# A spiking layer's second-half guess in 32 segments of 8 tokens in place of 16 of 16

## The edit

Half B's R, K, V guess is cut into 32 segments of 8 tokens. Its steps fall from `2 * (16 + 16) - 1` = 63 to `2 * (16 + 8) - 1` = 47 instructions, each over 3 x 32 = 96 elements of a partition in place of 3 x 16 = 48. The lead-in of its input buffer grows from one column to two, and the count that TensorE waits for before its 18 products becomes 47 - 8 in place of 63 - 8. The number of alternating steps, which ends when the R, K, V guess ends, follows from that; the rest of the program is as it was.

```diff
-                     .rearrange("p (c r s) -> p c r s", c=RKV, r=seg) for e, seg in ((0, SHORT), (2, LONG))]
+                     .rearrange("p (c r s) -> p c r s", c=RKV, r=SHORT) for e in (0, 2)]
...
-        LEAD_A, LEAD_B = -(-WARM_RKV // SHORT), -(-WARM_RKV // LONG)
-        wide_a, wide_b = LEAD_A + HN // SHORT, LEAD_B + HN // LONG
-        rkv_steps = [x_pair[:, 0:RKV * SHORT * wide_a].rearrange("p (c r s) -> p c r s", c=RKV, r=SHORT),
-                     sb("rkv_steps_b", [P, RKV, LONG, wide_b])]
+        LEAD = -(-WARM_RKV // SHORT)
+        wide = LEAD + HN // SHORT
+        rkv_steps = [x_pair[:, 0:RKV * SHORT * wide].rearrange("p (c r s) -> p c r s", c=RKV, r=SHORT),
+                     sb("rkv_steps_b", [P, RKV, SHORT, wide])]
...
-            pe.wait_ge(of_half[B].chain, scan_steps(WARM_RKV, LONG) - 8)
+            pe.wait_ge(of_half[B].chain, scan_steps(WARM_RKV, SHORT) - 8)
             keep_warm(18)
             block_out(B)
...
-                activation(rkv_steps[B][:, k, :, 0:LEAD_B],
-                           rkv_in[:, k, end - LEAD_B * LONG:end].rearrange("p (s r) -> p r s", r=LONG), ACT.Copy)\
+                activation(rkv_steps[B][:, k, :, 0:LEAD],
+                           rkv_in[:, k, end - LEAD * SHORT:end].rearrange("p (s r) -> p r s", r=SHORT), ACT.Copy)\
...
-            rkv_b = rkv_segments(B, LONG)
+            rkv_b = rkv_segments(B, SHORT)
```

More of the change, by code:

```diff
@@ L829, in rkv_fill @@
                 to = of_half[h]
-                seg, lead = (SHORT, LEAD_A) if h == A else (LONG, LEAD_B)
                 for k, bank, ready in ((2, side0[:, 0:HN], 1), (0, side1[:, 0:HN], 2), (1, side1[:, HN:2 * HN], 2)):
                     act.wait_ge(to.rkv_ps, ready)
-                    activation(rkv_steps[h][:, k, :, lead:], bank.rearrange("p (s r) -> p r s", r=seg),
+                    activation(rkv_steps[h][:, k, :, LEAD:], bank.rearrange("p (s r) -> p r s", r=SHORT),
                                ACT.Identity, scale=HALF).then_inc(to.rkv_filled, 1)
             def rkv_copy(h, k):
-                seg, lead = (SHORT, LEAD_A) if h == A else (LONG, LEAD_B)
                 now = slice(WARM_RKV + h * HN, WARM_RKV + (h + 1) * HN)
                 act.wait_ge(of_half[h].rkv_filled, RKV)
-                activation(rkv_in[:, k, now].rearrange("p (s r) -> p s r", r=seg),
-                           rkv_steps[h][:, k, :, lead:].rearrange("p r s -> p s r"), ACT.Copy)\
+                activation(rkv_in[:, k, now].rearrange("p (s r) -> p s r", r=SHORT),
+                           rkv_steps[h][:, k, :, LEAD:].rearrange("p r s -> p s r"), ACT.Copy)\
                     .then_inc(of_half[h].rkv_copied, 1)
@@ L961, in _ @@
             pool.wait_ge(s.q_done, 1)
-            st.did(g.memset(rkv_steps[A][:, :, :, 0:LEAD_A], 0.0))
+            st.did(g.memset(rkv_steps[A][:, :, :, 0:LEAD], 0.0))
             st.settle()
@@ L1328, in segments @@
                         if layer is rkv:
-                            row, at = (i - warm) % seg, (LEAD_A if h == A else LEAD_B) + (i - warm) // seg
+                            row, at = (i - warm) % seg, LEAD + (i - warm) // seg
                             x_i = rkv_steps[h][:, c:d, row, at:at + count]
@@ L1366, in rkv_spikes @@
             def rkv_spikes(h):
-                seg = SHORT if h == A else LONG
                 for c in (1, 2, 0):
-                    v.tensor_scalar(rkv_spike[:, c, span(h)].rearrange("p (s r) -> p s r", r=seg),
+                    v.tensor_scalar(rkv_spike[:, c, span(h)].rearrange("p (s r) -> p s r", r=SHORT),
                                     rkv_guess[h][:, c].rearrange("p r s -> p s r"), V_TH, None, ALU.is_ge)\
```

## What the kernel has to compute

```python
def lif_step(v, x_t):
    v = v + (x_t - v) * 0.5
    s = spike(v - 1.0)          # 1 where v >= 1
    v = v * (1.0 - s)
    return (v, s)

def srwkv(x):                   # x: [B, T, D]
    R, K, V = x @ Wr.T, x @ Wk.T, x @ Wv.T
    def step(carry, inp):       # over the T tokens, carry starts at 0
        h, vr, vk, vv = carry
        vr, r = lif_step(vr, r_in)
        vk, k = lif_step(vk, k_in)
        vv, v = lif_step(vv, v_in)
        h = h * 0.9 + k * v
        y = r * h
        return ((h, vr, vk, vv), y)
    x1 = layernorm(x + y @ Wo.T) * ln1_g + ln1_b
    s1 = lif_scan(x1 @ W1.T + b1)
    ffn_out = lif_scan(s1 @ W2.T + b2)
    return layernorm(x1 + ffn_out) * ln2_g + ln2_b
```

## Where the time went without the edit

| What | Value |
|---|---|
| device time, three executions | 181.24, 194.67 and 195.1 us (median 194.67) |
| the profiled execution's own device time | 181.53 us |
| its span on the slowest core, from first to last instruction | 179.7 us (177.5 to 179.7 over the cores) |
| busy: TensorE matmuls | 146.7 us, 82% |
| busy: VectorE | 139.4 us, 78% |
| busy: ScalarE | 71.3 us, 40% |
| chain that ended last: TensorE / VectorE / issue | 50% / 30% / 6% |
| mean granted TensorE clock of that core | 0.924 |

### Profiler output for the unedited kernel

How to read it: one execution, slowest core, us unless ns; L and a number is a source line. 1 busy time by engine, 2 the same in 40 slices (tenths; PEclk the granted TensorE clock), 3 DMA queues, 4 the chain that set the end, 5 groups by cost and what they waited for, 6 DMA issues and landing times.

```text
span 179.7 us, 3083 instructions; the slowest of 8 cores (177.5 to 179.7 us)
## 1 busy us (share of the span) xinstructions
PE 146.7 (82%) x980; PEld 118.7 (66%) x980; DVE 139.4 (78%) x563; ACT 71.3 (40%) x198; POOL 27.1 (15%) x60
## 2 busy tenths in 40 slices
PE   7889998999999999880059592596899968699993
PEld 2557688999899985640015270235899766599993
DVE  2587778667689995889997869989978998457663
ACT  4398343333566642356002164103254434353330
POOL 4204475800200003310000300220000002200000
PEclk9999999999999999997557969659699999999999
DMA  6898100000000000000000000000000000010001
GB/s 97 252 347 310 66 2 0 5 0 0 0 4 2 0 0 4 0 0 0 2 0 0 0 0 0 5 4 2 0 4 0 0 2 5 0 29 0 4 0 29
DMA packets 2818, 5.27 MB, mean 29 GB/s; under 512 B 368, under 2 KB 1648, under 8 KB 2672
## 3 DMA queue, kind: packets, MB, share of 16 engines
q1 hardware_dynamic: 2800, 5.06, 9.4%
HBM read 4.80 MB, written 0.26 MB: 28 GB/s over the span
## 4 chain that ended last, share of the span: by engine, by line
PE 50%; DVE 30%; issue 6%; ACT 4%; DMA 3%; POOL 3%; POOLq 1%; SPq 1%; DVEq 0%; ACTq 0%
PE down_bank L452 13%; DVE seg_v L1348 5%; PE down_bank L339 5%; DVE warm_u L1338 3%; DMA attn_w<-in_attn_w 3%; PE up_b L327 3%; PE up_b L328 3%; PE up_b L329 3%; PE up_a L327 3%; PE up_a L328 3%; PE up_a L329 3%; PE side L475 3%; DVE experts_f L1338 2%; DVE mismatch L1383 2%; DVE experts_f L1378 2%
## 5 line engine op out<-in xcount | busy, mean ns | idle before, releaser
L339 PE MATMUL down_bank<-warmer 128*128 128x512 bf16 x79 | 25.4, 470 | 14.2 <-DVE experts_f L1338 11.4
L452 PE MATMUL down_bank<-down_w,hidden 128*128 128x128 f32 x240 | 32.9, 281 | 1.2 <-DVE acc L1289 0.9
L452 PEld LDWEIGHTS down_bank<-down_w,hidden 128*128 128x128 f32 x240 | 30.2, 196 | 1.8 <-issue 1.2
L339 PEld LDWEIGHTS down_bank<-warmer 128*128 128x128 bf16 x79 | 9.0, 117 | 26.5 <-DVE experts_f L1338 11.7
L743 ACT ACTIVATE silu<-up_a 128x256 f32<-128x256 f32 x32 | 12.3, 384 | 22.5 <-PE up_a L329 16.5
L327 PE MATMUL up_a<-x_hi,experts_lo 128*128 128x256 f32 x56 | 19.1, 342 | 0.8 <-DVE hidden L1269 0.8
L327 PE MATMUL up_b<-x_hi,experts_lo 128*128 128x256 f32 x64 | 18.4, 287 | 0.8 <-issue 0.5
L328 PE MATMUL up_b<-x_hi,experts_hi 128*128 128x256 f32 x64 | 18.0, 282 | 0.0
L1348 DVE SCALAR_TENSOR_TENSOR seg_v<-warm_u 128x64 f32<-128x64 f32 (+2 forms) x80 | 17.1, 224 | 1.1
L329 PE MATMUL up_b<-x_lo,experts_hi 128*128 128x256 f32 x64 | 17.9, 280 | 0.0
L1269 DVE TENSOR_TENSOR hidden<-silu,up_a 128x256 f32<-128x256 f32 x32 | 13.3, 417 | 5.5 <-ACT silu L743 5.5
(11 more groups left out here) (251 smaller groups left out, 296.4 us busy)
## 6 DMA issues: line engine op xcount, KB each, us to landing
experts_f<-in_experts SPq DMA_DIRECT2D x4, 512.0 KB, 10.0
down_w<-in_down SPq DMA_DIRECT2D x1, 1024.0 KB, 11.9
x_tok<-in_x SPq DMA_DIRECT2D x1, 256.0 KB, 2.7
attn_w<-in_attn_w SPq DMA_DIRECT2D x1, 256.0 KB, 5.9
rkvo_w<-in_rkvo SPq DMA_DIRECT2D x1, 256.0 KB, 9.8
lif_w<-in_lif_w SPq DMA_DIRECT2D x1, 256.0 KB, 10.6
lif_f<-in_lif_w SPq DMA_DIRECT2D x1, 256.0 KB, 12.0
out_x<-moe_out SPq DMA_DIRECT2D x2, 128.0 KB, 1.9
```

The lines of the kernel that those rows point to most:

```text
L339: mm(bank[:], warmer[:, 0:P], warmer[:], start=True, stop=True)
L452: last = mm(down_bank[:, at * C:(at + 1) * C], hidden[:, e % 2, c, j * P:(j + 1) * P], down_w[:, e, c], start=(c == 0), stop=(c == CHUNKS ...
```

## Measured

Change in run time: +1.2%.

The changed kernel takes 183.55 us in the median of four runs (183.48 to 183.69); the kernel before took 181.24 and 181.37 us. The ratio is 1.0125, with a 95% interval of 1.01 to 1.0149: slower by 2.3 us. Two further executions of the kernel before, of 195.1 and 194.67 us, had one die slowed at a lower granted clock, and all ratios here leave such runs out.

The account below looks back on a forecast made before the run. VectorE's two dependent chains were taken to bound the stage, with TensorE waiting. Wider lone steps (+0.6), fewer pairs (13.4 to 11.0-11.2) and uncovered steps (+4.2) left +2.6; minus 0.4 and 1.2 gave +1.0: 182.5 us beside 181.5, range 180.8 to 184.6.

Parts of the forecast that it names:

- 35 pairs: VectorE's alternating steps: 35 pairs at 0.31 us take 11.0 to 11.2 us, where 51 pairs took 13.4 us.
- the two waits: VectorE's waits for Wo's product and half B's feed-forward input: to give back 0.4 and 1.2 us.
- The twelve lone steps: Steps half B's R, K, V guess takes alone on VectorE: each 0.05 us longer, 0.6 us in all.
- 16 feed-forward steps: Half A's feed-forward steps on VectorE, formerly hidden by the alternation: now run alone, +4.2 us.
- The wait of 1.15 us for Wo's product: VectorE's wait: to shrink by about 0.4 us, as TensorE's warming products are released some 2 us earlier.
- The wait of 1.17 us for half B's feed-forward input: VectorE's wait: to go, giving back 1.2 us, as the input moves earlier with Wo's product.
- The strongest way to the other side: Half B's branch (Wo, norm, W1) sets what follows: 2 us faster, 179.5 us; no chance of its own given.

## Afterwards

### Why the prediction was right or wrong

The forecast was +1.0 us, 182.5 us, within 180.8 to 184.6 us; the kernel took 183.55 us, +2.3 us. The direction and the range held, but the forecast was less than half of what came.

The main cause of the slowdown is the width of the steps. On VectorE a lone 64-wide step takes 0.26 us to the next that depends on it, and a pair of a 64-wide and a 48-wide step also takes 0.26 us. The 16 steps that the change removed were all in such pairs, so removing them saved nothing. Doubling the width made the 35 pairs that remain 0.31 us each, 1.6 us in all, and the twelve steps ahead of them 0.05 us longer each, 0.6 us: 2.2 us. It was shown from both sides: with the same 47 steps at the old width, on half of the segments, the kernel took 1.0003 of the kernel before (0.9959 to 1.0047); and the kernel before with 30 of its 63 steps at the new width, nothing else changed, took 1.0077 (1.0039 to 1.0116).

The step of the prediction that failed is its account of the waits, 0.4 us and 1.2 us given back and nothing lost. In the mean over the eight cores the two waits gave back 0.2 and 0.4 us, and a new wait, for half A's product with W2, took 0.4 us. Step by step:

- The twelve lone steps were to grow by 0.6 us. They did, by 0.05 us each, but the alternation began only 0.45 us later (81.04 against 80.59 us), as the gap from the start of the last lone step shrank from 0.29 to 0.18 us. Held nearly.
- 35 pairs were to take 11.0 to 11.2 us, and half B's R, K, V spikes to come 1.6 us earlier. The prediction's own 0.31 us a pair makes 10.9 us, not 11.0 to 11.2; they took 10.8 us, and the spikes came 2.1 us earlier. Held, with the gain taken 0.5 us too small.
- 16 feed-forward steps were to run alone for +4.2 us. They did, at 0.26 us each. Held, but booked in a misleading way: it reads as if the loss of cover cost 4.2 us. The kernel with lone steps and the old width lost nothing.
- The wait of 1.15 us for Wo's product was to shrink by 0.4 us. It did not on the slowest core: it grew to 1.35 us. TensorE's warming products began 2.1 us earlier, but what Wo multiplies was ready 2.1 us earlier too. In the mean over eight cores the wait fell from 0.93 to 0.77 us. So it was luck that half A's feed-forward spikes came 2.23 us later on the slowest core where 2.2 us had been forecast: the gain taken 0.5 us too small and the wait taken 0.6 us too short cancelled. In the mean over the cores they came 1.76 us later.
- The wait of 1.17 us for half B's feed-forward input was to go, and "what is left is 2.6 - 0.4 - 1.2 = +1.0 us, on the path to the last mixture". The wait did go on the slowest core, and half B's feed-forward guess began 0.94 us later there. But the wait of 1.17 us was not one of the kernel: it stood on the three cores whose W1 products ran at the lower granted clock (0.50), and the five others had none to give back, so the mean over the cores got back 0.4 us. The metric takes the slowest core, and after the change that is another core, with its low-clock stretch in another place.
- The sum ended there, and a wait that opened behind was left out. W1's product moved 1.9 us earlier and half A's spikes 2.2 us later, so TensorE stood idle for 4.52 us between them, where the slowest core had had no gap before; at the lower granted clock (0.50) W2's twelve products took 2.72 us in place of 1.80 us, and VectorE waited 0.80 us for them, 0.4 us in the mean over the cores. With a third of these products the wait was gone on all cores; the timed median fell by 0.3 us and the mean over the cores by 0.5 us. A further 0.2 us came in a wait for the layer norm's root in GpSimd (0.61 against 0.40 us).
- The strongest way to the other side, that Wo's branch sets what follows: it did come 1.9 us earlier and nothing followed it, since half A's feed-forward chain stood behind it in VectorE's program.

From the slowest core before to the slowest core after, the span grew by 2.1 us: 2.2 us at half A's spikes, by width, less 1.3 us given back, and 0.9 us and 0.2 us by the waits that opened or grew behind. In the mean over eight cores the change cost 1.76 us at half A's spikes, 1.36 us at the start of half B's guess, 1.84 us behind W2's product and 1.9 us at the end.

That the lower clock makes W2's product too late is shown across the cores. In the changed kernel the products start 0.8 us behind half A's first spike on all eight cores, and VectorE waits on the six where they last 2.17 us or more, not on the two where they last 1.92 and 2.00 us. With 20 products of zeros put ahead of them, W2's products took 1.47 us on every core, and on the three cores where they could still start 0.8 us behind the spike the wait was gone. On the other five the zeros delayed them to 2.1 us behind the spike, and the kernel, at 183.3 us, gained nothing that can be measured. What the clock costs in the kernel's time therefore stays open; the third of a product puts the whole wait at some 0.5 us.

### What to carry to other kernels

When two dependent chains of small instructions alternate on one engine, price a pair against the lone step of the chain that remains: if both take the same, fewer steps in the other chain are worth nothing there and wider steps cost their whole width. A wait read on the slowest core may be that core's own clock and not the kernel's; look at the same place on the other cores before you book it as time to be given back. And when one side of a meeting of two engines moves earlier and the other later, follow the idle engine one product further: what it does next may run at the lower clock.

### What the runs showed of the hardware

- VectorE lets an instruction that waits for nothing begin well before the one ahead has ended: 0.12 us behind the start of a 48-wide one, 0.14 us behind a 64-wide one and 0.17 us behind a 96-wide one, where their lengths are 0.20, 0.22 and 0.26 us. Doubling 48 to 96 elements thus costs 0.05 us in either count. Below are lone 48-wide steps and the first pair of the kernel before, then lone 96-wide steps of the changed one.

```profile
79.81 0.21 DVE L1348 SCALAR_TENSOR_TENSOR seg_v<-warm_u 128x48 f32<-128x48 f32 x1
80.05 0.21 DVE L1338 SCALAR_TENSOR_TENSOR warm_u<-seg_v,rkv_steps_b 128x48 f32<-128x48 f32 x1
...
80.70 0.20 DVE L1338 SCALAR_TENSOR_TENSOR warm_u<-seg_v,rkv_steps_b 128x48 f32<-128x48 f32 x1
80.82 0.34 DVE L1348 SCALAR_TENSOR_TENSOR seg_v<-warm_u 128x64 f32<-128x64 f32 x2
```

```profile
80.28 0.26 DVE L1346 SCALAR_TENSOR_TENSOR seg_v<-warm_u 128x96 f32<-128x96 f32 x1
80.57 0.26 DVE L1336 SCALAR_TENSOR_TENSOR warm_u<-seg_v,rkv_steps_b 128x96 f32<-128x96 f32 x1
```

The Trainium skill ("VectorE: DVE Perf Modes", section "The TRN2 errata — SBUF-src ops pay a fixed extra latency per instruction") puts it as "a single large tile pays it once; many small tiles pay it per-tile". The trace agrees for a chain that runs alone, where 48 elements take 0.24 us from step to step and 96 take 0.29 us; in the pairs, 0.26 us with a 48-wide step and 0.31 us with a 96-wide one, the larger tile saved nothing, as a lone 64-wide step takes 0.26 us too.
- The lower clock moved rather than vanished. In the changed kernel with 20 warming products ahead of W2's, core 2 ran W2's products at full clock without a wait behind them, and core 1 waited 0.85 us there. But from 113 to 116 us core 2 was granted 0.50 and core 1 0.83, and TensorE began half A's work of the last mixture at 122.35 us on both. The mean over eight cores was 122.38 us, against 121.62 us without the warming products.
